# A gamma multiply and a residual add moved from GpSimd to DVE, and the denominators' weights moved ahead

### What is the reference?

```python
xn = layernorm(x)                          # 16 x 256 rows of 128
# layer 0: gated linear recurrence, then its own norm with gamma and beta; 8 experts, 2 per row
x = x + (norm(recurrence(xn)) * gamma + beta) + mixture_of_experts(xn)
xn = layernorm(x)
# layer 1: causal linear attention, 16 heads of 8
Q, K, V = feature(xn @ Wq), feature(xn @ Wk), xn @ Wv
Z = 1 / (sum_d(Q * cumsum(K, axis=1)) + EPS)
out = causal_dot_product(Q, K, V) * Z      # Q[t] . sum_{s<=t} K[s] V[s]
x = x + out @ Wo + bo + low_rank_ffn(xn)
```

### What was edited?

`base` leaves GpSimd's program. Its two instructions (recurrence's output times gamma, then added to x) stand on DVE at the head of `summed`, ahead of the sums with the fetched rows. On DVE the scan that sums the keys and the product that weighs the denominators (`key_sums`, `weigh`) stand right behind the two feature instructions; before, the scan stood between two read-outs and the product behind `attention`. Two waits are added on DVE, in `denominator` and in `spread_of`.

```diff
@@ GpSimd
-            def base(g):
-                xs = x_all[:, GT * g:GT * g + GT, :]
-                ys = y_all[:, GT * g:GT * g + GT, :]
-                pool.wait_ge(s_yn_ready, g - 1)
-                chain.mark(pool.tensor_tensor(ys, ys, row(gam_bc), ALU.mult))
-                chain.wait()
-                pool.tensor_tensor(xs, xs, ys, ALU.add).then_inc(s_base_ready, 1)
...
-            base(2)
             gathers(3)
             for n in range(1, GROUPS):
...
                     outer(n, q)
-                if m + 1 < GROUPS:
-                    base(m + 1)
                 if m + 2 < GROUPS:
                     gathers(m + 2)
@@ DVE
             def denominator(g):
                 dve.wait_ge(s_denprod_ready, g + 1)
+                if g:
+                    dve.wait_ge(s_attn_ready, g)
...
             def spread_of(m, w):
                 dve.wait_ge(s_bn_ready, m)
+                if m > 1:
+                    dve.wait_ge(s_norm_ready, m - 1)
...
             def summed(m):
                 ahead = (m + 2,) if m + 2 < GROUPS else ()
+                xs = x_all[:, GT * m:GT * m + GT, :]
+                ys = y_all[:, GT * m:GT * m + GT, :]
+                dve.wait_ge(s_yn_ready, m - 1)
+                chain.mark(v.tensor_tensor(ys, ys, gam_bc[:, :].rearrange("p (a d) -> p a d", a=1).broadcast_to([P, GT, D]), ALU.mult))
+                chain.wait()
+                v.tensor_tensor(xs, xs, ys, ALU.add).then_inc(s_base_ready, 1)
                 dve.wait_ge(s_base_ready, m - 1)
                 outputs(m, 0)
...
                 if front:
                     feature(n, 0)
                     feature(n, 1)
+                    key_sums(n)
+                    weigh(n)
                 read_out(g, 2)
                 fold(g, 2)
-                if front:
-                    key_sums(n)
                 read_out(g, 3)
                 fold(g, 3)
                 if g:
                     delivered(g - 1)
                 invert(g)
                 attention(g)
                 if front:
-                    weigh(n)
                     denominator(n)
```

### What did one profiled run look like?

How to read it: one execution, slowest core, us unless ns; L and a number is a source line. 1 busy time by engine, 2 the same in 40 slices (tenths; PEclk the granted TensorE clock), 3 DMA queues, 4 the chain that set the end, 5 groups by cost and what they waited for, 6 DMA issues and landing times.

```text
span 539.8 us, 9196 instructions
## 1 busy us (share of the span) xinstructions
PE 455.6 (84%) x2698; PEld 324.5 (60%) x2698; DVE 389.9 (72%) x1094; ACT 271.3 (50%) x645; POOL 301.4 (56%) x285
## 2 busy tenths in 40 slices
PE   1899969899999999999975077969795989799975
PEld 1898969787889899899954032325341534244333
DVE  4998797125486786778886691979884898789871
ACT  0334673567757667666631063727362746364400
POOL 6110005654555565666202779898989898964700
PEclk9999998799999999999998566979997999899995
DMA  8993001167367447453062210101010101000001
GB/s 187 234 310 106 2 1 30 39 187 186 99 157 226 129 128 219 124 176 58 19 196 74 53 49 5 39 1 39 19 36 25 38 22 37 22 1 21 19 0 40
DMA packets 57903, 45.26 MB, mean 84 GB/s; under 512 B 9632, under 2 KB 54176, under 8 KB 57856
## 3 DMA queue, kind: packets, MB, share of 16 engines
q1 hardware_dynamic: 51248, 33.27, 21.2%
q0 software_dynamic: 4544, 9.32, 8.0%
q10 hardware_dynamic: 2064, 2.10, 1.2%
HBM read 35.17 MB, written 9.50 MB: 83 GB/s over the span
## 4 chain that ended last, share of the span: by engine, by line
PE 47%; POOL 25%; DVE 13%; issue 8%; DMA 2%; ACT 1%; SPq 1%; DVEq 1%; ACTq 0%; POOLq 0%
POOL w_sb L484 12%; PE psum L701 9%; PE psum L712 9%; POOL xg_all L523 5%; PE psum L795 4%; PE psum L564 4%; PE psum L565 3%; POOL rstd L506 2%; POOL big L523 2%; PE psum L799 2%; POOL toep L523 2%; PE psum L666 2%; PE psum L586 1%; DMA x_all<-in_x 1%; PE psum L688 1%
## 5 line engine op out<-in xcount | busy, mean ns | idle before, releaser
L449 POOL DMA_INDIRECT xt<-rows,source x62 | 60.2, 972 | 96.1 <-DVE source L1265 45.1
L484 POOL DMA_INDIRECT w_sb<-slots_out,pos x64 | 64.2, 1004 | 45.1 <-DMA slots_out<-xt 26.6
L701 PE MATMUL psum<-xT,mid 128*128 128x256 f32 x312 | 75.8, 387 | 1.4 <-ACT mid L948 1.0
L712 PEld LDWEIGHTS psum<-w_sb,mid 128*128 128x128 f32 x624 | 75.6, 192 | 2.0
L712 PE MATMUL psum<-w_sb,mid 128*128 x624 | 75.8, 275 | 0.0
L1399 DVE TENSOR_TENSOR toep<-psum,xn_all 128x1024 f32<-128x1024 f32 x32 | 38.8, 1219 | 39.0 <-PE psum L799 19.5
L948 ACT ACTIVATE mid<-psum,b_sb 128x256 f32<-128x256 f32 x156 | 61.6, 479 | 5.6 <-PE psum L701 2.0
L701 PEld LDWEIGHTS psum<-xT,mid 128*128 128x128 f32 x312 | 57.3, 194 | 8.6 <-issue 2.2
L564 PE MATMUL psum<-big 128*128 128x128 f32 (+5 forms) x224 | 46.6, 291 | 12.9 <-POOL big L406 11.9
L1319 DVE TENSOR_TENSOR xt<-psum,xt 128x256 f32<-128x256 f32 x31 | 13.1, 424 | 45.6 <-PE psum L712 40.4
L565 PE MATMUL psum<-big 128*128 128x128 f32 (+2 forms) x224 | 44.9, 284 | 0.0
(11 more groups left out here) (212 smaller groups left out, 998.7 us busy)
## 6 DMA issues: line engine op xcount, KB each, us to landing
big<-impulse_responses SPq DMA_DIRECT2D x4, 2048.0 KB, 10.8
toep<-impulse_responses SPq DMA_DIRECT2D x3, 2048.0 KB, 12.1
w_sb<-in_w SPq DMA_DIRECT2D x8, 512.0 KB, 8.5
slots_out<-xt SPq DMA_DIRECT2D x7, 512.0 KB, 4.3
x_all<-in_x SPq DMA_DIRECT2D x4, 512.0 KB, 6.4
rows<-xn_all SPq DMA_DIRECT2D x4, 512.0 KB, 5.7
toep<-impulse_responses ACTq DMA_DIRECT2D x1, 2048.0 KB, 8.1
out_x<-mid SPq DMA_DIRECT2D x8, 256.0 KB, 2.3
```

The lines of the kernel that those rows point to most:

```text
L449: pool.indirect_dma_start(out=xt(j)[:, q, :], out_offset=None, in_=xn_dram.ap(), in_offset=bass.IndirectOffsetOnAxis(ap=source[:, MQ * j + ...
L484: pool.indirect_dma_start(out=dst[:, t, :], out_offset=None, in_=slots_out.ap(), in_offset=bass.IndirectOffsetOnAxis(ap=pos[:, k, t:t + 1] ...
L701: last = mm(bank[h][:, MW * c:MW * c + MW], w1s[:, j % 2, f:f + P], xT[:, j % 2, :], start=True, stop=True)
L712: last = mm(bank[2 + j % 2][:, P * q:P * q + P], hT[:, j % 2, c, P * q:P * q + P], w2_sb[:, bass.ds(e, 1), c, :].rearrange("p a d -> p (a ...
```

### What were the times without the change?

| what | before |
|---|---|
| time, median of 3 | 543.57 us (543.46 to 543.7) |
| profiled execution: its time / its span | 541.59 us / 539.8 us |
| granted TensorE clock, mean | 0.929 |
| TensorE, VectorE, ScalarE, GpSimd busy | 84%, 72%, 50%, 56% of the span |
| chain that ended last | PE 47%, POOL 25%, DVE 13%, issue 8% |

### What was expected?

The prediction took GpSimd to bound the second layer from about 324 to 460 us. It summed 543.6 - 11 (five groups at 2.2 us) + 2 (last groups) = 534.6 us, with 529 to 541 us in 8 of 10 cases.

### Did it help?

Run time went down by 2.3%.

The changed kernel takes 530.32 us (median of 4, 529.57 to 532.85) against 543.52 us before (543.41 to 543.7): ratio 0.9765, 95% interval 0.9731 to 0.9799, 13.2 us less. The two profiled executions are 541.59 and 529.74 us; their spans, 539.8 and 528.0 us, differ by 11.8 us, and the traces can only place these.

The account below looks back on a forecast made before the run.

Parts of the forecast that it names:

- GpSimd bounds, and 2.75 us a group lie on its chain; count 2.2 of them, five times, 11 us: Second layer, about 324 to 460 us: GpSimd holds the chain; removing its two instructions saves 11 us over groups 2 to 6.
- DVE's two instructions take 1.4 us, and its round is then as long as GpSimd's, 24 to 25 us: Second layer: the moved operations cost DVE 1.4 us a group; its round becomes 24 to 25 us, GpSimd's 24.6.
- DVE's busy time would stay near 22 of 25 us: Second layer: DVE, busy for 21.6 of 25 us before the change, was to stay near 22.
- The weights, moved ahead, give about 2 us a group back: DVE's denominators' weights, behind the features, mostly precede GpSimd's outer products: 1.02 instead of 3.29 us, about 2 us back.
- The scan was taken at its 1.22 us throughout: DVE's round: scan and weights counted together as 2.2 us, which now delay both remaining read-outs.
- the step that named the weights as what the reorder saves: DVE's reorder: weights put behind the features return about 2 us where GpSimd's outer products had slowed them.
- In the last groups take off 2 us: Last groups, TensorE on the chain: GpSimd's relief worth nothing, DVE's 1.4 us and later read-outs delay running sums, 2 us lost.
- The forecast loss: Last groups: 2 us lost because DVE's added 1.4 us and later read-outs can make TensorE's running sums wait.
- Strongest way to slower: DVE becomes the bound, 548 us: Second layer: weights still at 3.3 us, read-outs hold TensorE's running sums about 3 us in seven rounds; slower 0.11.
- The sum was 534.6 us: Whole kernel: 543.6 less 11 us gained plus 2 us lost in the last groups gives 534.6 us.
- The wrong tail term: Last groups, where TensorE carries the chain: the 2 us loss counted against the gain.

### Why the prediction came out as it did

Main cause. Up to 460 us GpSimd's program sets the pace of the second layer, and the two removed instructions (the pair: the multiply by gamma and the add to x) stood on its chain, 2.75 us in a round of 27.4. Leaving them out of the kernel before made it 14.9 us faster (543.8 to 528.9). Put on DVE they cost something again, and how much depends on where DVE's key scan stands: with scan and weights in their old places DVE became the bound and the kernel took 539.6 us; with both behind the features it took 530.3 us; with the scan moved and the weights put back, 529.8 us. So the measured 13.2 us are the pair's relief of GpSimd, kept because the scan, once moved, no longer runs against GpSimd's outer products. The move of the scan and weights alone, with the pair left on GpSimd, gave 5.5 us (538.3).

"GpSimd bounds, and 2.75 us a group lie on its chain; count 2.2 of them, five times, 11 us": held in its sum, in part by luck. Five rounds went from 133.3 to 122.7 us, 10.6 us or 2.1 a round, but unevenly (1.6, 2.7, 3.9, 0.3 and 2.1 us), and what was missing from 2.75 was not DVE's round. The stretch in which the pair had stood, up to the next inverse root, lost 12.5 us; the outer products lost 2.0 (52.2 to 50.2), since the weights no longer run against them; the inverse roots, up to the outer products, grew by 4.0 (15.4 to 19.4).

"DVE's two instructions take 1.4 us, and its round is then as long as GpSimd's, 24 to 25 us": held closely. They took 0.68 and 0.69 us. From one group's features to the next (370.89 to 394.56) DVE's round was 23.7 us where it waited for nothing that took long; in the next (394.56 to 420.45) it was 25.9, with 3.4 us of waiting for TensorE. GpSimd's was 24.7 and 24.8. That DVE's busy time would stay near 22 of 25 us did not hold: it was 24.5, since about the same work now comes in shorter rounds. The cost was there, but not by DVE being the bound: the 1.4 us push DVE's scan and weights onto GpSimd's inverse root, which with the instructions around it takes 3.94 us instead of 2.81 (19.4 instead of 14.0 us over the five rounds). Without the pair on either engine the kernel took 524.9 us; with two row sums of the same length in its place, 528.8 us.

"The weights, moved ahead, give about 2 us a group back": the instruction did (3.29 us to 1.04), the time did not depend on it; with the weights alone put back the kernel took 529.8 us. On DVE the attention product, which now meets the outer products, took part of it back (11.6 us over the five rounds instead of 7.9). On GpSimd the weights, put back, lengthen the outer products (53.4 us over the five rounds instead of 50.2), and moved ahead, they lengthen the inverse roots (19.4 us instead of 15.7).

The scan was taken at its 1.22 us throughout, and that it could collide was not seen. Before, in each of the five rounds, the scan ended before the outer products began (1.22 us). With the pair on DVE the scan comes 1.4 us later while GpSimd, rid of the pair, comes earlier, and in its old place the scan took 3.35 us in each steady round. GpSimd's coming earlier is not enough for that: with the pair left out and scan and weights in their old places the scan stayed at 1.22 us in the five rounds, and the kernel took 528.9 us. So for the change as made, the step that named the weights as what the reorder saves was wrong; the scan's place decides (539.6 against 529.8 us). With the pair left out, where the scan collides in neither order in the five rounds, the reorder still gave 4.0 us (528.9 to 524.9), and there the outer products show 3.1 of them (53.4 to 50.3 us), the weights' share.

"In the last groups take off 2 us": this term failed, in size and sign. The stretch from the sixth group's first outer product to the end went from 79.7 to 78.6 us, a gain of 1.1. Two things met there. TensorE comes out of the last long wait at another clock; the timeline's first running sums of that group and the windows row (granted clock, third figure from the end) before the change, then after:

```profile
462.58 3.68 PE L795 MATMUL psum<-toep,causal 128*128 128x512 f32 x4 [4.51 <-POOL toep L523]
```

```profile
462.50:466.30 3.80, 3.72 (x8) 1.21 (x12) 3.77 (x3) 0.45 (x1) 3.80 (x3) 0.55 0.00 0
```

```profile
451.86 1.98 PE L781 MATMUL psum<-toep,causal 128*128 128x512 f32 x4 [0.76 <-POOL toep L512]
```

```profile
451.80:454.00 2.20, 2.14 (x8) 0.84 (x12) 2.17 (x4) 0.59 (x2) 2.20 (x2) 1.00 0.00 0
```

Before, TensorE had idled for 4.51 us and was granted 0.55 of full speed, near the lower level of 1.2 GHz; after, it had idled for 0.76 us and kept 2.4 GHz. The same four matmuls took 3.68 and 1.98 us, which is the 1.7 us by which the stretch up to the next projections shrank (11.91 to 10.22 us). The forecast loss is there too, but smaller. In the last group the chain of the changed kernel leaves TensorE for DVE (start us, duration us, engine, tile, line):

```profile
488.29 2.67 DVE xn_all L1374
490.98 1.23 DVE etab L1396
...
492.30 2.94 issue
495.24 1.23 DVE toep L1385
```

Feature, scan and weights stand ahead of the read-out, and two of them run against outer products: the feature takes 2.66 us instead of 0.76, the weights 3.09 instead of 1.02; from that group's projections to the end the kernel lost 0.6 us (45.95 to 46.56). With the weights put back the stretch from the sixth group on was 0.9 us shorter (77.7), and the five rounds 0.7 us longer: no net change.

"Strongest way to slower: DVE becomes the bound, 548 us": the mechanism exists, as the kernel with the pair on DVE and the old order shows, but its price was overstated; even there the time was 539.6 us, since GpSimd's relief is not lost as a whole. (Seven rounds of 3 us against a gain of 13.7 would make 551 us; the 548 is not their sum.)

The sum was 534.6 us, 4.3 above the measured median. The wrong tail term is 3.1 of it (2 us loss against 1.1 gain). The rest is near the 1.3 us that come from the profiled execution of before having been 1.9 us quicker than the median, that of after only 0.6; where the other executions spend that time no trace here shows.

The mechanism behind the collisions. With the pair on DVE and scan and weights in their old places, the first outer product began at 381.65 and the scan at 381.82; the scan ended at 385.17, and one of the four outer products took 3.37 us instead of 2.43, the longest in this view (shortest, median and longest in ns):

```profile
L512 POOL TENSOR_TENSOR xg_all<-xn_all,etab x4: 2430/2676/3365, 381.7 to 389.8; 128x1024 f32<-128x1024 f32 x4
```

The scan lost 2.1 us and the product 0.9, not far from the other's whole instruction (2.43 and 1.22 us). The Trainium skill, SBUF — State Buffer, section "Who interferes with whom", says that a DVE instruction with two SBUF inputs contends with a GpSimd instruction that reads SBUF, since its second input comes through a read interface that both share; its section "SBUF: two separate sides" says that the one that starts first keeps the shared ports for its whole instruction and the other is blocked. The trace agrees: scan 1.22 to 3.35 us, weights 1.03 to 3.27; the read-outs, with one input in PSUM, stay at about 1.2 us throughout. The Trainium skill, SBUF — State Buffer, section "Who interferes with whom", also reports a probe in which a tensor_tensor did not stall a DMA issued by GpSimd. Here it did, a little: an indirect DMA's issue beside the moved pair took up to 1.46 us against 0.94, and 0.95 beside the row sums with one SBUF input; the measurement decides.

### What carries over to other kernels?

Price work that is moved off a bounding engine twice: what leaves that engine's chain, and what that engine, now earlier, and the one that takes the work, now later, run into. On DVE and GpSimd look, for each DVE instruction with two SBUF inputs, at what GpSimd is doing at that moment, before and after the shift; an instruction that was not slow where the old trace was bound (the scan, 1.22 us in each of the five rounds) can be the one that takes the gain away. Where two engines' rounds lie within a microsecond of each other, a reorder that costs no instruction can decide which of them bounds.

### What did the runs show of the hardware that was not expected?

A very short GpSimd instruction pays as well: the 128x8 inverse root (1.68 us alone) took 2.46 us beside DVE's scan and weights, and the 128x8 add in front of it 0.7 to 1.0 us instead of 0.24. And the issue of an indirect DMA grew from 0.94 us to as much as 1.46 beside the moved pair and 1.90 beside the key scan, as in the kernel before:

```profile
401.63 1.22 DVE L1410 TENSOR_TENSOR_SCAN etab<-scan_mask,xn_all 128x512 f32<-128x512 f32 x1
401.70 1.90 POOL L484 DMA_INDIRECT w_sb<-slots_out,pos  x1 [0.30 <-issue]
```

Beside the two row sums with a single SBUF input it did not change (0.94 to 0.95 us). Two SBUF inputs alone do not say how much: beside the 128x128 sums with the fetched rows, which have two as well, the issue took 0.94 to 1.08 us in the kernel before and the changed one.
